# Graph attention with a residual norm on one core: ScalarE's half of a load of adj is issued ahead of the mask, not behind it

**Trace summary.** How to read it: one execution, slowest core, us unless ns; L and a number is a source line. 1 busy time by engine, 2 the same in 40 slices (tenths; PEclk the granted TensorE clock), 3 DMA queues, 4 the chain that set the end, 5 groups by cost and what they waited for, 6 DMA issues and landing times.

```text
span 937.4 us, 8084 instructions
## 1 busy us (share of the span) xinstructions
PE 918.1 (98%) x2449; PEld 446.7 (48%) x2449; DVE 896.4 (96%) x1556; ACT 511.9 (55%) x265; POOL 45.8 (5%) x94
## 2 busy tenths in 40 slices
PE   7899999999999999999999999999999999999996
PEld 6644444444444444444444444444444444444785
DVE  3799999999999999999999999999999999999995
ACT  3755575654728455473854637375472746546350
POOL 3000000000000000000000000000000000000000
PEclk8999999999999999999999999999999999999999
DMA  9999999999999999999999999999999999999800
GB/s 272 306 345 347 346 342 347 297 348 284 336 329 286 347 260 352 286 319 345 270 348 266 352 302 313 347 267 348 264 347 314 301 345 273 346 276 337 279 12 14
DMA packets 276417, 281.60 MB, mean 300 GB/s; under 512 B 10080, under 2 KB 272736, under 8 KB 276368
## 3 DMA queue, kind: packets, MB, share of 16 engines
q1 hardware_dynamic: 136496, 136.14, 50.3%
q10 hardware_dynamic: 136192, 135.55, 49.9%
q0 software_dynamic: 3680, 9.34, 2.9%
HBM read 276.76 MB, written 4.23 MB: 300 GB/s over the span
## 4 chain that ended last, share of the span: by engine, by line
PE 89%; DMA 6%; ACT 2%; DVE 1%; issue 1%; ACTq 0%; SPq 0%; DVEq 0%
PE acc L914 81%; DMA adj_sb<-in_adj_dram 5%; PE acc L923 3%; PE proj L923 3%; ACT mask_sb L421 1%; PE turned L939 1%; DMA x_sb<-in_x_dram 1%; PE proj L882 1%; PE proj L874 0%; PE turned L882 0%; ACTq L299 0%; ACT whv L454 0%; PE acc L893 0%; DVE whv L639 0%; DVE pt L626 0%
## 5 line engine op out<-in xcount | busy, mean ns | idle before, releaser
L914 PE MATMUL acc<-pt,whv 128*128 128x512 f32 x1920 | 828.0, 593 | 2.1 <-DVE pt L626 2.1
L626 DVE SCALAR_TENSOR_TENSOR pt<-rho,q,mask_t 128x512 f32<-128x512 f32 x1024 | 695.7, 744 | 8.9 <-PE acc L914 7.7
L914 PEld LDWEIGHTS acc<-pt,whv 128*128 128x128 f32 x1920 | 363.8, 190 | 454.7 <-issue 357.0
L421 ACT ACTIVATE mask_sb<-adj_sb 128x4096 uint8<-128x4096 int32 x127 | 455.9, 3610 | 113.8 <-DMA adj_sb<-in_adj_dram 108.3
L595 DVE STREAM_TRANSPOSE mask_t<-mask_sb 128x1024 uint32<-128x1024 uint32 x127 | 157.6, 1241 | 0.0
L504 ACT ACTIVATE std<-mv,eps_sb 128x4 f32<-128x4 f32 (+1 forms) x17 | 5.0, 297 | 184.5 <-DVE mv L713 184.5
L384 POOL DMA_DIRECT2D out_dram<-o_sb x60 | 29.6, 500 | 517.0 <-ACT o_sb L512 517.0
L490 ACT COPY ht<-acc 128x512 f32<-128x512 f32 x15 | 8.8, 585 | 57.6 <-PE acc L914 55.5
L923 PE MATMUL proj<-pt,whv 128*128 128x256 f32 x128 | 37.1, 379 | 0.0
L923 PE MATMUL acc<-pt,whv 128*128 128x256 f32 x128 | 37.0, 380 | 0.0
L512 ACT ACTIVATE o_sb<-y,shift,rstd 128x128 f32<-128x128 f32 x61 | 25.2, 482 | 20.0 <-DVE shift L723 20.0
(11 more groups left out here) (78 smaller groups left out, 120.3 us busy)
## 6 DMA issues: line engine op xcount, KB each, us to landing
adj_sb<-in_adj_dram ACTq DMA_DIRECT2D x256, 512.0 KB, 15.0
adj_sb<-in_adj_dram SPq DMA_DIRECT2D x256, 512.0 KB, 13.5
rho<-rho_dram POOLq DMA_DIRECT2D x15, 256.0 KB, 6.2
out_dram<-o_sb POOLq DMA_DIRECT2D x60, 64.0 KB, 5.3
x_sb<-in_x_dram SPq DMA_DIRECT2D x13, 128.0 KB, 8.9
x_sb<-in_x_dram POOLq DMA_DIRECT2D x11, 128.0 KB, 8.7
x_sb<-in_x_dram ACTq DMA_DIRECT2D x8, 128.0 KB, 9.2
out_dram<-o_sb SPq DMA_DIRECT2D x6, 32.0 KB, 1.7
```

What stands on the lines that cost most here:

```text
L421: nc.scalar.activation(words, bits, ACT.Relu, scale=MASK_SCALE).then_inc(mask_ready, 1)
L626: nc.vector.scalar_tensor_tensor(out=pt[:, n % PR, :], in0=rho[:, g % 2, :], scalar=q[:, t:t + 1], in1=mask_bytes[w // LU % MT + w % LU * ...
L914: nc.tensor.matmul(acc[g % 2][:, :], whv[:, t, 0:D], pt[:, n % PR, :], start=t == 0, stop=t == RT - 1).then_inc(pt_used, 1)
```

**Old kernel.**

| | us |
|---|---|
| time, median of 3 runs (938.19 to 949.38) | 938.94 |
| profiled execution, its own time | 939.27 |
| its span | 937.4 |
| TensorE busy | 918.1 (98%) |
| VectorE busy | 896.4 (96%) |
| ScalarE busy | 511.9 (55%) |
| ScalarE idle until a slot of adj landed | 108.3, in 51 waits |
| one mask on ScalarE | 3.61 |
| transfer of adj, ScalarE's queue, issue to landing | 15.0 |
| transfer of adj, SyncE's queue, issue to landing | 13.5 |

**Task.**

```python
# x: (8192, 128) f32, adj: (8192, 8192) f32, W: (128, 128), a: (256,)
Wh = x @ W
e_src = Wh @ a[:d_out]
e_dst = Wh @ a[d_out:]
e = leaky_relu(e_src[:, None] + e_dst[None, :], 0.2)
mask = (adj > 0) | eye(N)
e = where(mask, e, -9e15)
alpha = softmax(e, axis=1)
h = alpha @ Wh
return layernorm(x + h, axis=-1)
```

**Patch.** In ScalarE's loop over the masks the two calls change places: the two transfers of slot m + 3 are issued ahead of mask m's wait for its own slot, where they stood behind mask m. Nothing else changes; the wait on mask m - 1 inside `load_next` stays.

```diff
             for m in range(1, MASKS):
+
+                load_next(m + AR - 1)
                 mask(m)
-                load_next(m + AR - 1)
                 g, c = m // NC, m % NC
                 if m == 4:
                     act.wait_ge(above_ready, 1)
```

**Outcome.** New time over old: 1.0825, so slower.

| | before | after |
|---|---|---|
| time, median (lowest to highest), us | 939.11 (938.19 to 949.38), 4 runs | 1036.76 (1018.70 to 1140.99), 4 runs |
| profiled execution / its span, us | 939.27 / 937.4 | 1019.57 / 1017.7 |
| TensorE busy, us | 918.1 | 937.5 |
| DMA, mean over the span, GB/s | 300 | 276 |

The ratio is 1.0825, with a 95% interval of 1.0698 to 1.0953. The changed kernel scatters more from run to run than the one before, and the ratio is taken from its least disturbed runs.

A forecast was written before the change was run, and what follows sets the result against it. The prediction took TensorE's pace to bound the kernel from about 106 us, and costed only the head, which hangs on adj's transfers and ScalarE. A net 3.4 us there gave 939 + 3.4 = 942.4 us, range 938.6 to 947.0.

The forecast's parts named there:

- Where the change acts: From about 106 us the kernel runs at TensorE's pace; only the head before it hangs on adj transfers and ScalarE.
- The terms of the head: Head: mask 1 costs VectorE and TensorE 2.5 us, mask 2 near 0.7; copy of first sums 3.6 later; net about 3.4.
- The 3.4 us of the sum: Net loss forecast in the head, added to 939 us; a 2.1 us TensorE wait takes up the early loss.
- The issues are held for room in the queue and nothing covers them now: ScalarE's backlogged queue: two transfers hold it 5.69 us at 99.08 us, and move ahead of the 3.62 us mask that covered them.
- the 5 that was read from the old order: ScalarE's backlogged stretches: 5 us of issue time, read as waiting for queue room that comes no earlier.
- Each mask slides by up to 5 us, the cadence stays, and the later copies absorb the slide: Backlogged stretches: masks slide up to about 5 us at the transfers' cadence; later copies, waiting 4 us each for TensorE, absorb it.
- The transfers lose nothing: Backlogged stretches: adj's transfers neither lose nor gain, and one slot's cadence stays their own.
- The rival, 937 us, with the wait for the first copy gone: Head: issues end 2.5 us earlier, first copy directly follows its mask, 2.1 us wait goes, 937 us; no separate chance given.

**Why the prediction was wrong.**

The main cause of the loss: time on ScalarE that nothing covers. Its two transfers of a slot (2 MB of adj) are held until its queue has room, and with the issues ahead of the mask, the instruction of 3.62 us that turns a slot into bytes, nothing runs beside that. ScalarE spent 2.88 us per slot so, where it had spent 0.87 (2.17 against 0.77 from 107 to 440 us, 3.55 against 0.86 from 500 to 900 us; worked out from the records of the two traces). Before the change ScalarE waited on "issue" ahead of none of its masks in the list of its waits; after it, 345.1 us. It then handles a slot in 8.07 us (from 666 to 690 us) where TensorE needs one each 6.92 us (an eighth of a group's 55.37 us), its copies of the finished groups' sums come late, and TensorE waits 60.8 us for them instead of 2.1. TensorE's busy time adds 19.4 us, as its granted clock falls to 0.50 behind such a wait. The two make 78.1 of the 80.3 us by which the span grew. There is a second part. The serial time of the first stretch still fitted TensorE's pace, and TensorE stayed full. The loss came as the transfers slowed down, from 311 GB/s, the rate that TensorE's pace takes, to some 265, and held ScalarE longer at each issue. How the one brings on the other stays open.

One run shows that serial time on ScalarE is enough, and two agree with it. With the old order kept and 2.75 us of other work on ScalarE added per slot, the time was 1010.0 and 1011.6 us, and the transfers slowed down as well. With one of the two transfers put back behind the mask it was 980.0 us at the median and 958.2 at the lowest, a part of the loss. With ScalarE's transfers halved in size a pair of issues took 1.26 us, and the changed order ran in 936.9 us, against 940.0 before; that run also moved 23% fewer bytes, so it doesn't show by itself that the room in the queue was what counted.

Step by step:

- *Where the change acts.* The prediction said that from 106 us on the kernel runs at TensorE's pace and only the head has to be costed. Here it failed first. It was true of the kernel before, but with little in hand: ScalarE reached the copies 4 us early on average (55.5 us in 14 waits).
- *The terms of the head.* The forecast put mask 1 at 42.37 us, in place of 38.86, and took that for the end of the issues before mask 2. It was the end of mask 1, at 42.46; the issue was over at 41.17. Mask 1 started at 38.90 after the change. The copy of the first sums came 1.1 us later, at 105.91 us, where 3.6 was forecast. The 3.4 us of the sum were for the head alone, and nothing in it stood for the groups behind, where the loss came.
- *The issues are held for room in the queue and nothing covers them now.* Right, and it is what sets the loss off. The pair took 2.0 to 3.2 us in the head rather than the 5 that was read from the old order. A later start that finds more room would explain it: the pair of 99.08 us now starts at 100.31, and not 2.5 us earlier.
- *Each mask slides by up to 5 us, the cadence stays, and the later copies absorb the slide.* This is the step that decided. A slide was taken as paid once. But mask and issues now follow each other on one engine, and their sum is a period, not a delay. In the head it is 3.6 + 2.0 to 3.2 us and still fits in 6.92 us. In the groups it has to fit beside the wait for VectorE's statistics, the copies and the normalisation, and from 666 to 690 us it was 8.07 us.
- *The transfers lose nothing.* Wrong. From about 450 us on they ran mostly at 240 to 290 GB/s where the kernel before had 348 in its backlogged stretches, and 311 on average where TensorE was never idle. From 600 to 700 us a pair of issues took 3.2 to 5.1 us, but for 1.27 us behind each group's wait for the statistics, so the period grew with it. That late masks, slower transfers and longer issues feed each other is likely, but wasn't shown. The run with the extra work on ScalarE had the same fall, from 349 to 266 GB/s, with every transfer issued in its old place.
- *The rival, 937 us, with the wait for the first copy gone.* It didn't come. The issues did end earlier and the copy did stand directly behind its mask, but that mask itself was 3.3 us later (102.38 against 99.07 us), and the wait for the copy was 2.38 us after and 2.10 us before. With the halved transfers no wait of TensorE for these copies was left, and the time was 936.9 us.

The Trainium skill, on the page "DMA: Bandwidth & Descriptors", section "Rules for kernel authors", says to issue a DMA early, to compute, and to wait for it late. With the halved transfers the early issue did no harm here (1.26 us for a pair and 936.9 us in all, against 940.0 for the old order with whole ones). With the whole transfers and a full queue it cost time (3.2 to 5.1 us for a pair, 1036.8 us against 939.1), and the measurement decides. The same page, in "Issuing engines are not separate DMA queues", holds that what issuing from several engines saves is sequencer time, which is usually small beside the DMA itself. Here a pair's 3.2 to 5.1 us are a good part of the 12.7 us from issue to landing (median of the run), and as long as the mask of 3.62 us that stands behind it; what it costs the kernel is measured against that mask.

What stays open is why the transfers slow down at all. It isn't by itself the distance between the addresses that the two queues read: with ScalarE's half read from the other half of adj the rate held 348 GB/s up to 660 us. It goes with a widening of each slot's landing: from the first to the last of its 64 completion events it took 7.8 us in the second group and 17.8 us in the fourteenth (11.6 and 9.1 us in the kernel before; means of the eight slots of a group, worked out from the landing events). Which of the two drives the other wasn't shown.

**What to carry to other kernels.**

In this kernel a transfer's issue on a computing engine cost what its queue made it wait. Read that time in the row of the issue, where the queue is full, and put it where a long instruction of the same engine already runs. If it moves ahead of that instruction, add the two and hold the sum against the period of the stage, not against the slack of one event. A larger ring of buffers didn't help here: the changed order took 1050.6 and 1091.4 us with five. Look also at the rate that the full pace takes, 311 GB/s here, and at what the transfers give late in the run.

**What the hardware showed that I had not expected.**

- With both queues loaded a 1 KB packet took 51 ns at the median and the two moved 348 GB/s. From 666 to 669 us of the kernel before, when ScalarE's queue had run nearly dry (66 of 627 packets), they took 88 ns and the rate was 207 GB/s. In the changed kernel they took 64 to 67 ns from 500 to 900 us, with both queues loaded. The DMA share in the profile was 1.10 and 1.11 at 346 and at 265 GB/s, so that share doesn't tell a full path from a slow one.
- The slow-down takes hundreds of microseconds to come. The changed kernel kept TensorE full from 107 to 440 us with 2.17 us of serial time per slot on ScalarE already, in place of 0.77, so a look at the first groups would have shown no loss.
- The kernel before is near this edge too. On the chips of the experiments its runs went from 936.8 to 975.6 us.
